# Attention router order, early expert choice for 24 of 32 tiles, spaced gathers, and two small moves

### What does this kernel compute?

```python
x = x + W2(fft_low(gelu(W1 x + b1))) + b2
t = x.reshape(16, 256, 192)
t = t + attn(layernorm(t))        # per token: 12 heads of 16, one shared key and value
h = layernorm(t)
probs = softmax(h @ gate_w.T)     # 8 experts
p, idx = top_k(probs, 2);  p = p / (p.sum(-1) + 1e-8)
y = sum_k p_k * down[idx_k] @ (silu(gate_bank[idx_k] h) * (up_bank[idx_k] h))
out = t + y
```

### What was edited?

`AHEAD` falls from 10 to 7, and of the seven first gathers only three are issued at once: each later one waits until the tile three before it has been transposed. The choice of experts becomes a function that runs twice, for the first 24 tiles on VectorE at the end of the attention block, and for the last 8 in the routing block. In attention `norm_route` of quad n-3 now comes right behind the copy of the products of turn n, where quad n-2 was scaled at the turn's end; the last turns keep the old order. The row of ones in `xb` is filled by GpSimd and not by VectorE, the last `finish` of the convolution comes before the last `split`, the table `desc` is loaded in attention, and TensorE's filler matmuls ahead of the first expert tile are 11 and not 16.

```diff
-AHEAD = XR - 2
+AHEAD = 7
+AT_ONCE = 3
...
+EARLY = (QUADS - 2) * QT
...
+        with ExitStack() as middle:
+            choice = [middle.enter_context(nc.sbuf_tensor(n, [P, TILES, EXPERTS], F32)) for n in ("pr", "m1", "m2", "both", "gates", "desc")]
+            attention_phase(nc, xs, shift, rstd, eye, wqa, wqb, cos_t, sin_t, gate_w, rows, row_tiles, wd, down_in, lg, choice, iotas[1], out)
+            routing_phase(nc, lg, choice, tri, iotas, row_tiles, idx_map, tile_exp, switch, out, scattered)
...
                 finish(last, 0)
+                finish(last, 1)
                 split(last, 1)
-                finish(last, 1)
...
+                sp.dma_start(desc[:], desc_table).then_inc(desc_in, 16)
...
-                pe.wait_ge(bias_row, 1)
...
                 turn(0, 0)
+                pe.wait_ge(bias_row, 1)
                 for n in range(QUADS + LAG_OUT):
...
                     copy_products(*turned(0, n), project=n < QUADS, route=n >= LAG_OUT)
+                    if LAG <= n < QUADS:
+                        norm_route(*turned(0, n - LAG))
                     if n + 1 < QUADS:
                         out_of_psum(*turned(0, n + 1))
                     if 0 <= n - LAG < QUADS:
                         route_out_of_psum(*turned(0, n - LAG))
                     if n < QUADS:
                         exponential(*turned(0, n))
-                    if 0 <= n - RING < QUADS:
+                    if QUADS - 1 <= n < QUADS + RING:
                         norm_route(*turned(0, n - RING))
+                    if n == EARLY // QT + LAG_OUT - 1:
+                        act.wait_ge(early_less, 1)
+                        nc.scalar.activation(pr[:, 0:EARLY], lg[:, 0:EARLY], ACT.Exp).then_inc(early_ex, 1)
             @block.gpsimd
...
                 pool.wait_ge(filled, 2)
+                nc.gpsimd.memset(xb[CB:CB + 1, :, :], 1.0).then_inc(bias_row, 1)
+                pool.wait_ge(bias_row, 1)
...
-                nc.vector.memset(xb[CB:CB + 1, :, :], 1.0).then_inc(bias_row, 1)
...
+                dve.wait_ge(desc_in, 16)
+                dve.wait_ge(cp_done, made(EARLY // QT + LAG_OUT - 1))
+                n = EARLY * EXPERTS
+                free = prod[:].rearrange("p t h d -> p (t h d)")
+                work = [free[:, k * n:k * n + n].rearrange("p (t e) -> p t e", e=EXPERTS) for k in range(2)]
+                work.append(free[:, 2 * n:2 * n + 12 * EARLY].rearrange("p (k t) -> p k t", k=12))
+                choose_experts(nc, dve, then, lg, choice, work, slice(0, EARLY), early_less, early_ex, early_chosen, early_gates)
...
+def choose_experts(nc, dve, then, lg, choice, work, at, diff_done, ex_done, chosen, gates_done):
+    pr, m1, m2, both, gates, desc = choice
+    tmp, tmp2, red = work
+    tt2, ts = nc.vector.tensor_tensor, nc.vector.tensor_scalar
+    def reduce(dst, src, op):
+        then(nc.vector.tensor_reduce(dst, src, AX.X, op))
+    def over(ap):
+        return bcast(ap, 2, EXPERTS)
+    mx, sm, rs, p1, f1, p2, f2, dn, rd, g1, g2 = (red[:, k, :] for k in range(11))
+    reduce(mx, lg[:, at], ALU.max)
+    tt2(lg[:, at], lg[:, at], over(mx), ALU.subtract).then_inc(diff_done, 1)
+    dve.wait_ge(ex_done, 1)
+    reduce(sm, pr[:, at], ALU.add)
+    then(nc.vector.reciprocal(rs, sm))
+    then(tt2(pr[:, at], pr[:, at], over(rs), ALU.mult))
+    reduce(p1, pr[:, at], ALU.max)
+    then(tt2(tmp[:], pr[:, at], over(p1), ALU.is_equal))
+    then(tt2(tmp2[:], tmp[:], desc[:, at], ALU.mult))
+    reduce(f1, tmp2[:], ALU.max)
+    then(tt2(m1[:, at], desc[:, at], over(f1), ALU.is_equal))
+    then(nc.vector.scalar_tensor_tensor(out=tmp[:], in0=m1[:, at], scalar=-2.0, in1=pr[:, at],
+                                        op0=ALU.mult, op1=ALU.add))
+    reduce(p2, tmp[:], ALU.max)
+    then(tt2(tmp2[:], tmp[:], over(p2), ALU.is_equal))
+    then(tt2(tmp[:], tmp2[:], desc[:, at], ALU.mult))
+    reduce(f2, tmp[:], ALU.max)
+    then(tt2(m2[:, at], desc[:, at], over(f2), ALU.is_equal))
+    tt2(both[:, at], m1[:, at], m2[:, at], ALU.add).then_inc(chosen, 1)
+    then(tt2(dn, p1, p2, ALU.add))
+    then(ts(dn, dn, 1e-8, None, ALU.add))
+    then(nc.vector.reciprocal(rd, dn))
+    tt2(g1, p1, rd, ALU.mult)
+    then(tt2(g2, p2, rd, ALU.mult))
+    tt2(tmp[:], m1[:, at], over(g1), ALU.mult)
+    then(tt2(tmp2[:], m2[:, at], over(g2), ALU.mult))
+    tt2(gates[:, at], tmp[:], tmp2[:], ALU.add).then_inc(gates_done, 1)
...
-                nc.scalar.activation(pr[:], lg[:], ACT.Exp).then_inc(ex_done, 1)
+                nc.scalar.activation(pr[:, EARLY:T], lg[:, EARLY:T], ACT.Exp).then_inc(ex_done, 1)
...
+                choose_experts(nc, dve, then, lg, choice, [v[:, EARLY:T] for v in (tmp, tmp2)] + [red[:, :, EARLY:T]],
+                               slice(EARLY, T), diff_done, ex_done, chosen, gates_done)
...
                 for j in range(AHEAD):
+                    if j >= AT_ONCE:
+                        pool.wait_ge(xt_done, made(j - AT_ONCE))
                     gather(j)
...
-                keep_busy(16)
+                keep_busy(11)
                 turn_x(0, 0)
```

More of the change, by code:

```diff
@@ L109, in program @@
         wqa, wqb = keep("wqa", [P, QW]), keep("wqb", [CB + 1, QW])
-        gates = keep("gates", [P, 6 * EXPERTS])
+        gate_w = keep("gate_w", [P, 6 * EXPERTS])
         cos_t, sin_t = keep("cos_t", [P, QT, 24]), keep("sin_t", [P, QT, 24])
@@ L113, in program @@
                   for dst, src in ((cos_t, cos), (sin_t, sin)) for h in range(2)]
-        later = [(wqa[:], wqkv[0:P, :]), (wqb[:], wqkv[P:C + 1, :]), (gates[:], gate)] + tables
+        later = [(wqa[:], wqkv[0:P, :]), (wqb[:], wqkv[P:C + 1, :]), (gate_w[:], gate)] + tables
         down_in = whole.enter_context(nc.semaphore("down_in"))
@@ L118, in program @@
                    later, down, wd, down_in)
-        attention_phase(nc, xs, shift, rstd, eye, wqa, wqb, cos_t, sin_t, gates, rows, row_tiles, wd, down_in, lg, out)
         scattered = [whole.enter_context(nc.semaphore(f"scattered{s}")) for s in range(SR)]
-        routing_phase(nc, lg, tri, iotas, row_tiles, idx_map, tile_exp, switch, out, scattered)
+        with ExitStack() as middle:
+            choice = [middle.enter_context(nc.sbuf_tensor(n, [P, TILES, EXPERTS], F32)) for n in ("pr", "m1", "m2", "both", "gates", "desc")]
+            attention_phase(nc, xs, shift, rstd, eye, wqa, wqb, cos_t, sin_t, gate_w, rows, row_tiles, wd, down_in, lg, choice, iotas[1], out)
+            routing_phase(nc, lg, choice, tri, iotas, row_tiles, idx_map, tile_exp, switch, out, scattered)
         expert_phase(nc, eye, rows, out, wa_hi, wa_lo, wb_hi, wb_lo, wd, idx_map, tile_exp, switch, scattered)
@@ L507, in transposes, with attention_phase @@
     return ins
-def attention_phase(nc, xs, shift, rstd, eye, wqa, wqb, cos_t, sin_t, gates, rows, row_tiles, wd, down_in, lg, out):
+def attention_phase(nc, xs, shift, rstd, eye, wqa, wqb, cos_t, sin_t, gate_w, rows, row_tiles, wd, down_in, lg, choice, desc_table, out):
+    pr, desc = choice[0], choice[5]
     with ExitStack() as stack:
@@ L549, in attention_phase @@
         hi_done, pool_turn, dve_turn = a.sem("hi_done"), a.sem("pool_turn"), a.sem("dve_turn")
+        desc_in, early_chain = a.sem("desc_in"), a.sem("early_chain")
+        early_less, early_ex, early_chosen, early_gates = (a.sem(n) for n in ("early_less", "early_ex", "early_chosen", "early_gates"))
         xr_done, rtr_done, rev_done = a.sem("xr_done"), a.sem("rtr_done"), a.sem("rev_done")
@@ L620, in products @@
                             for k in range(3):
-                                ins = nc.tensor.matmul(pair, ra[:, bass.ts(3 * h + k, P)], gates[:, bass.ts(k, 2 * EXPERTS)],
+                                ins = nc.tensor.matmul(pair, ra[:, bass.ts(3 * h + k, P)], gate_w[:, bass.ts(k, 2 * EXPERTS)],
                                                        start=(k == 0), stop=(k == 2))
@@ L821, in _, with then @@
                 residual(last, 1)
-def routing_phase(nc, lg, tri, iotas, row_tiles, idx_map, tile_exp, switch, out, scattered):
+                steps = [0]
+                def then(ins):
+                    ins.then_inc(early_chain, 1)
+                    steps[0] += 1
+                    dve.wait_ge(early_chain, steps[0])
+                dve.wait_ge(desc_in, 16)
+                dve.wait_ge(cp_done, made(EARLY // QT + LAG_OUT - 1))
+                n = EARLY * EXPERTS
+                free = prod[:].rearrange("p t h d -> p (t h d)")
@@ L826, in routing_phase @@
+def routing_phase(nc, lg, choice, tri, iotas, row_tiles, idx_map, tile_exp, switch, out, scattered):
     E, T = EXPERTS, TILES
+    pr, m1, m2, both, gates, desc = choice
     with ExitStack() as stack:
@@ L831, in routing_phase @@
         io = a.sb("io", [P, P])
-        desc = a.sb("desc", [P, T, E])
         first = a.sb("first", [P, E, T])
@@ L836, in routing_phase @@
         no_place = a.sb("no_place", [P, TILES_MAX])
```

(5 more changed lines are left out.)

### Where does the old version spend its time?

How to read it: one execution, slowest core, us unless ns; L and a number is a source line. 1 busy time by engine, 2 the same in 40 slices (tenths; PEclk the granted TensorE clock), 3 DMA queues, 4 the chain that set the end, 5 groups by cost and what they waited for, 6 DMA issues and landing times.

```text
span 464.7 us, 8849 instructions
## 1 busy us (share of the span) xinstructions
PE 368.3 (79%) x2155; PEld 351.3 (76%) x2156; DVE 276.9 (60%) x723; ACT 222.3 (48%) x517; POOL 280.3 (60%) x300
## 2 busy tenths in 40 slices
PE   4687616767969462297599999999999999999990
PEld 4677615656857352197499999999999999999990
DVE  1376873598675616994156566566666666656650
ACT  1575614425454240193145555655655555555550
POOL 0255774677555722004448788788888887887643
PEclk9787865986795555556889999999999999999996
DMA  7979770002223252101214444444444444444432
GB/s 197 262 212 265 189 230 12 0 1 80 79 92 122 86 165 88 11 0 47 71 23 79 71 74 80 69 74 80 68 73 75 72 74 72 71 79 70 58 37 25
DMA packets 45814, 41.03 MB, mean 88 GB/s; under 512 B 14041, under 2 KB 39868, under 8 KB 45788
## 3 DMA queue, kind: packets, MB, share of 16 engines
q0 software_dynamic: 13824, 16.98, 22.4%
q1 hardware_dynamic: 31964, 23.77, 18.7%
HBM read 25.75 MB, written 14.98 MB: 88 GB/s over the span
## 4 chain that ended last, share of the span: by engine, by line
PE 49%; issue 1%; another core or an unknown queue 1%; DMA 1%; DVE 0%; POOLq 0%; POOL 0%; ACT 0%; SPq 0%; ACTq 0%; DVEq 0%
PE moe_ps_y L1136 8%; PE moe_ps_h L1122 5%; PE moe_ps_u L1111 3%; PE moe_ps_u L1112 3%; PE moe_ps_u L1115 3%; PE moe_ps_u L1113 3%; PE moe_ps_u L1114 3%; PE moe_ps_gt L1115 3%; PE moe_ps_y L1138 3%; PE moe_ps_gt L1112 3%; PE moe_ps_gt L1114 3%; PE moe_ps_gt L1113 3%; PE moe_ps_gt L1111 3%; PE moe_ps_y L1135 2%; PE moe_ps_x L1103 2%; PE moe_ps_x L1102 2%
## 5 line engine op out<-in xcount | busy, mean ns | idle before, releaser
L1077 POOL DMA_INDIRECT out<-moe_y,idx_map x71 | 112.9, 1590 | 41.8 <-DVE moe_y L1290 18.9
L1069 POOL DMA_INDIRECT moe_xt<-rows,idx_map x71 | 69.7, 982 | 55.4 <-POOLq L863 34.0
L1219 ACT ACTIVATE moe_yy<-moe_ps_y,moe_xt 128x384 f32<-128x384 f32 x71 | 41.3, 582 | 72.0 <-PE moe_ps_y L1136 50.8
L1136 PE MATMUL moe_ps_y<-wd,moe_h_hi 128*128 x213 | 70.0, 353 | 0.6 <-DVE moe_h_lo L1282 0.6
L1290 DVE TENSOR_TENSOR moe_y<-moe_yy 128x192 f32<-128x192 f32 x71 | 25.6, 360 | 57.6 <-ACT moe_yy L1219 45.8
L1199 ACT ACTIVATE moe_x_hi<-moe_ps_x 128x256 fp32r<-128x256 f32 x71 | 27.4, 385 | 38.7 <-PE moe_ps_x L1103 31.0
L1276 DVE TENSOR_TENSOR moe_hid<-moe_ps_u,moe_sg 128x384 f32<-128x384 f32 x71 | 38.9, 548 | 5.3 <-remote 4.7
L1282 DVE TENSOR_TENSOR moe_h_lo<-moe_ps_h,moe_h_hi 128x384 fp32r<-128x384 f32 x71 | 39.6, 558 | 3.8 <-ACT moe_h_hi L1211 1.5
L1136 PEld LDWEIGHTS moe_ps_y<-wd,moe_h_hi 128*128 128x128 f32 x213 | 40.2, 189 | 0.8 <-issue 0.8
L1266 DVE TENSOR_TENSOR moe_x_lo<-moe_ps_x,moe_x_hi 128x128 fp32r<-128x128 f32 x71 | 20.7, 292 | 30.6 <-ACT moe_x_hi L1199 24.0
L1122 PE MATMUL moe_ps_h<-eye,moe_hid 128*128 128x128 f32 x213 | 35.7, 277 | 3.8 <-DVE moe_hid L1276 3.8
(11 more groups left out here) (190 smaller groups left out, 1058.1 us busy)
## 6 DMA issues: line engine op xcount, KB each, us to landing
xs<-in_x SPq DMA_DIRECT2D x8, 384.0 KB, 6.1
conv_stage<-in_wgu SPq DMA_DIRECT2D x8, 384.0 KB, 4.1
conv_stage<-in_wgu SPq DMA_DIRECT2D x16, 192.0 KB, 5.1
rows<-attn_xr SPq DMA_DIRECT2D x8, 384.0 KB, 2.7
out<-xs SPq DMA_DIRECT2D x8, 384.0 KB, 3.2
wd<-in_down SPq DMA_DIRECT2D x8, 288.0 KB, 4.5
conv_xta<-in_xT SPq DMA_DIRECT2D x8, 256.0 KB, 4.6
moe_xt<-rows,idx_map POOLq DMA_INDIRECT x71
```

The source lines that it names most:

```text
L1069: nc.gpsimd.indirect_dma_start(xt[:, slot, :], None, rows.ap(), bass.IndirectOffsetOnAxis(ap=idx_map[:, j, 0:1], axis=0)).then_inc(gathere ...
L1077: nc.gpsimd.indirect_dma_start(out, bass.IndirectOffsetOnAxis(ap=idx_map[:, j, 1:2], axis=0), y[:, j % YR, :], None, compute_op=ALU.add).t ...
L1136: ins = nc.tensor.matmul(both, hi, halves, start=(k == 0), stop=(k == 2))
L1219: nc.scalar.activation(yy[:, s].rearrange("p h c -> p (h c)"), ps_y[:, s, 0:2 * C], ACT.Copy, scale=xt[:, slot, bass.ds(GC + e, 1)]).then_ ...
```

### How long did it take before?

| | |
|---|---|
| median of 3 runs | 462.71 us (462.18 to 465.33) |
| profiled execution, its own time | 466.48 us |
| span of that execution | 464.7 us |
| TensorE busy, over the span | 368.3 us, 79% |
| VectorE, ScalarE, GpSimd busy | 276.9, 222.3, 280.3 us |
| mean granted TensorE clock | 0.837 |

### Faster or slower?

New time over old: 0.9849, so faster.

| | before | changed |
|---|---|---|
| median of 20 runs | 463.74 us (459.40 to 468.67) | 460.71 us (451.41 to 465.19) |
| ratio of the undisturbed runs | | 0.9849, 95% interval 0.9806 to 0.9893 |
| profiled execution, span | 464.7 us | 453.6 us |
| mean granted clock in it | 0.837 | 0.847 |

The ratio is taken over the undisturbed runs alone, which are 6 of 20 for the changed kernel (451.4 to 458.1 us) and 17 of 20 for the kernel before (up to 466.2 us), so it leans to the changed kernel's best runs. The gain is 1.5% by that ratio and 0.7%, 3.0 us, by the medians of all runs. The profiled pair, with 11.1 us, shows more than a typical run has.

The account below looks back on a forecast made before the run. TensorE is busy without a gap from about 235 us, so gains lie in chains of waits ahead of it. Terms of -2, -2, -2 and -5 us sum to -11 us, 452 us; with loop doubts 452.5 us, range 446 to 458.5.

Parts of the forecast that it names:

- the gathers: Expert start: engines stand still 4.7 us while the last of ten gathers are issued; three at once gives about -5 us.
- The attention loop: Five attention turns: moved scaling gains about 1 us a full-clock turn, loses up to 1.9 at half clock; about -2 us.
- GpSimd's ring: Attention at full clock: the 10 us turn closes over GpSimd's deviation, then the 1.86 us scaling, behind which the copy stands.
- The stage ends: Before attention: 1.26 us weight split ahead of the last statistics, 0.91 us fill ahead of the first normalisation; together about -2 us.
- The early choice: Choice of experts: early part ends near 178.5 us, then a chain of about 4.6 us for 8.1; about -2 us.

### Why was the prediction right in direction and wrong in two of its terms?

It forecast 452.5 us, 2.2% under the 462.7 us that it started from, in a range up to 458.5 us. Measured are 1.5% by the ratio (1.1 to 1.9%), or about 455.7 us on that base, inside the range; by the medians of all runs it is 0.7%, and the changed kernel's median of 460.7 us lies above the range. That the profiled pair shows the forecast 11 us is partly luck: 1.4 us of it fell before anything changed, and two of the four terms, counted with 4 us together, did not come.

**The main cause is the gathers.** Before, GpSimd issues ten gathers in a row at the expert stage's start, and meanwhile VectorE and ScalarE stand still with their inputs ready, and TensorE waits 3.77 us for VectorE's product. With three at once and seven ahead, put into the kernel before by themselves, the kernel took 458.07 us against 463.35 us, ratio 0.9883 (0.982 to 0.9946). VectorE's idle there was 4.0 to 4.7 us with ten in a row, 2.27 us with seven, none with three. The prediction had this term at 5 us and named the gathers; alone they gave 5.4 us.

The profiled pair shows 7.5 us for the stretch from the finished list of rows to the first finished tile. Of these, 0.7 us had gone when TensorE began its first transpose of gathered rows (16 fillers took 4.46 us before, 11 take 3.86 us), 5.8 us more when VectorE began the first tile's hidden product (`moe_hid`), and 1.0 us behind it, where TensorE ran at half clock before (0.52 from 229 to 235 us). The 23.9 us of the kernel before are also the longest of three traces with ten gathers in a row; the other two have 22.35 and 22.43 us.

What the engines wait for wasn't shown. The prediction read it as instructions that load behind the gathers. The Trainium skill, "Runtime: NRT & Kernel Launch", section "Instruction fetch mechanics", says that a taken branch to a target outside the loaded window makes the engine wait for a DMA fetch. That is compatible with a standstill that ends on VectorE at 229.12 and on ScalarE at 229.15 us, 2.2 us behind the last gather; no run here separates this from another cause.

**The attention loop, said to be worth 2 us, costs time: this is the step that failed.** The prediction took the scaling of 1.86 us out of GpSimd's ring. It counted 1 us gained for a turn at full clock and 2 us in the first, up to 1.9 us lost for one at half clock, and two turns on each side. These prices don't add up to 2 us: 3 to 4 us gained less 3.8 us lost is about nothing. The prices of single turns were right: with the scaling alone moved, a turn mostly at full clock (0.90) took 8.7 us (10.0 before), and one whose products ran at half clock 13.1 us (11.3 before). But such gains hardly came in the changed kernel. Its first turn took 10.0 us, where it was 10.4 us, as the copy that ends it waits 2.27 us for VectorE. One turn at half clock took 13.2 us, and three with a mean clock of 0.67 to 0.83 took 9.9 to 10.1 us. TensorE waits for the scaled rows each time, 1.15 to 3.01 us, where before it did three times of five, 0.90 to 2.41 us.

Moved alone, the scaling made the kernel slower, 465.31 us against 463.13 us, ratio 1.0044 (1.0001 to 1.0088), which only just leaves out no difference. Single traces don't settle it: the five turns took 50.3, 50.35, 51.3 and 53.1 us in four kernels with the scaling in its old place, and 50.9, 53.0, 53.2 and 54.6 us in four with the new one. The clock sides with the ratio: the four kernels that have the scaling in the new place have a median granted clock of 0.827 to 0.835 over their runs, those with it in the old place 0.836 to 0.847. That the clock is lower because TensorE waits in every turn is inferred from the rows; no run took away the wait and kept the place. The changed kernel's profiled execution had 0.847 and its median run 0.83, which goes with a typical run gaining so much less than the profiled one.

**The stage ends, said to be worth 2 us, are worth nothing measurable.** The prediction added the 1.26 us split and the 0.91 us fill. In the changed kernel VectorE's first normalisation comes 0.94 us sooner, and TensorE's first matmul 0.4 us sooner (70.71 less 58.87 us, against 72.52 less 60.27 us). The split now runs beside GpSimd's deviation, whose first step takes 0.74 us and not 0.23 us. And the fill had cost next to nothing: behind GpSimd's last deviation step of the convolution VectorE began the fill after 1.0 us and the normalisation after 1.9 us, and without the fill the normalisation still begins only after 1.7 us. The normalisation of eight tiles beside GpSimd's fill of 0.95 us takes 2.98 us, and took 2.41 us beside none. The Trainium skill, "SBUF — State Buffer", section "SBUF: two separate sides", describes a port pair that GpSimd and some kinds of VectorE instruction lock for a whole instruction; the slower rows are compatible with that, and don't prove it. With both moves alone the ratio was 0.9993 (0.9961 to 1.0025).

**The early choice came out nearly as said, at 1.0 to 1.8 us for a forecast 2 us.** Attention ends 1.6 us later, since VectorE's early part waits for an exponential behind ScalarE's last scaling (168.80 us) and ends at 176.96 us; the chain behind it is 3.4 us shorter (2.6 and 3.3 us in two other kernels with the early choice). With the whole choice back in the routing stage these two stretches were again 28.3 and 10.3 us, and the kernel took 462.06 us, ratio 0.9946 (0.991 to 0.9981).

Parts alone, 5.4 us gained with the gathers, 1.8 us by the choice, 0.3 us at the stage ends, less 2.0 us for the scaling, make 5.5 us or 1.2%: inside the interval of the measured ratio, and more than the 3.0 us between the medians. By the same prices the changed kernel with the scaling back in its old place should gain 7.5 us, and its ratio of 0.9822 is 8.2 us, but over only 4 runs; with the whole choice back in the routing stage it should gain 3.7 us, and 0.9946 is 2.5 us. One kernel doesn't fit: the changed one with seven gathers at once in place of three should by its stretch have kept about 4 us, and took 463.17 us against 463.35 us, ratio 0.999 (0.9949 to 1.0032). Its attention stage was the longest of all eight traces, 112.8 us where the others have 104.9 to 111.1 us; why stays open.

### What carries over to other kernels?

Where several engines stand still together with their inputs ready, look at what is being issued in bulk at that time, and issue only what the next few steps need. Before an instruction is taken out of one ring of waits, add up the ring that it enters at both clocks, and ask whether the new wait of TensorE lowers its clock: here a gain of 1.3 us in a turn at full clock stood against a loss of 1.8 us in one at half clock, and the kernel with the move alone was 2 us slower. A move whose price was read off an instruction's duration is worth only what the next waiting engine sees of it, and a single profiled pair can show a gain of which the medians have about a quarter.

### What did the runs show of the hardware?

- VectorE and ScalarE stand still with their inputs ready while GpSimd issues gathers in a row. VectorE's idle was 2.27 us with seven, 4.0 to 4.7 us with ten and none with three, and it ended 1.4 to 2.2 us behind the last gather's issue. The DMA engines had a mean share of only 0.34 and 0.41 there in two traces with ten.
- The execution time on one core follows the granted clock: of the changed kernel's 20 runs the fastest had 0.852 and 451.4 us, the slowest 0.823 and 465.2 us, with the same program and data.
- With a fill of 0.91 us taken from the head of a stage, VectorE's next instruction started only 0.2 us sooner, 1.7 us and not 1.9 us behind GpSimd's last step of the stage before.
